# Attention probabilities turned by VectorE and a pass through DRAM in place of TensorE transposes

**Profile.** One profiled execution on the slowest core, in us unless ns is written; L12 is line 12 of the kernel. 1 busy time (PEld: TensorE's weight loads), 2 busy tenths in 40 slices (PEclk: granted clock), 3 DMA queues, 4 the chain that ended last, 5 costly groups with the idle time before them and its releaser, 6 DMA issues.

```text
span 1735.9 us, 23571 instructions
## 1 busy us (share of the span) xinstructions
PE 1728.5 (100%) x8004; PEld 1444.6 (83%) x8004; DVE 1252.6 (72%) x2413; ACT 511.5 (29%) x871; POOL 579.7 (33%) x596
## 2 busy tenths in 40 slices
PE   9999999999999999999999999999999999999998
PEld 8888888888888888888888888888888888888887
DVE  6777868676777868689876677667766776677673
ACT  4334334233334334234322222222222222222221
POOL 3645565463645565561221012111211121112110
PEclk9999999999999999999999999999999999999999
DMA  8525263543525262554012021202120211021201
GB/s 282 176 87 184 77 204 97 169 139 127 175 85 184 76 205 96 176 201 157 25 49 74 25 72 48 72 24 72 48 72 24 72 48 72 24 72 48 72 0 49
DMA packets 102482, 172.00 MB, mean 99 GB/s; under 512 B 7218, under 2 KB 31026, under 8 KB 102452
## 3 DMA queue, kind: packets, MB, share of 16 engines
q1 hardware_dynamic: 101444, 168.73, 29.4%
q0 software_dynamic: 432, 1.84, 0.3%
q10 hardware_dynamic: 576, 1.05, 0.2%
HBM read 121.25 MB, written 50.34 MB: 99 GB/s over the span
## 4 chain that ended last, share of the span: by engine, by line
PE 99%; DVE 0%; DMA 0%; issue 0%; ACT 0%; POOLq 0%; POOL 0%
PE psum L493 43%; PE psum L1092 27%; PE psum L1106 27%; PE psum L528 2%; PE psum L535 0%; PE psum L619 0%; PE psum L621 0%; DMA wqT_raw<-wqT_in 0%; DVE bn L1249 0%; DVE stage L1245 0%; PE psum L615 0%; PE psum L603 0%; PE psum L1074 0%; DVE wq_lo L967 0%; ACT wq_hi L713 0%
## 5 line engine op out<-in xcount | busy, mean ns | idle before, releaser
L1092 PE MATMUL psum<-x1T_hi,weights 128*128 128x512 f32 x1024 | 398.9, 390 | 0.0
L1092 PE MATMUL psum<-x1T_lo,weights 128*128 128x512 f32 x1024 | 398.4, 389 | 0.0
L1106 PE MATMUL psum<-w2t,hid_hi 128*128 128x512 f32 x1024 | 398.4, 389 | 0.0
L1106 PE MATMUL psum<-w2t,hid_lo 128*128 128x512 f32 x1024 | 398.4, 389 | 0.0
L1144 ACT ACTIVATE hid<-psum,b_col 128x512 f32<-128x512 f32 x256 | 176.7, 690 | 705.7 <-PE psum L1092 705.7
L1237 DVE CAST hid_hi<-hid 128x512 fp32r<-128x512 f32 x240 | 117.1, 488 | 237.9 <-ACT hid L1144 237.0
L1092 PEld LDWEIGHTS psum<-x1T_hi,weights 128*128 128x128 f32 x1024 | 192.4, 188 | 40.3 <-DVE weights L258 0.4
L1106 PEld LDWEIGHTS psum<-w2t,hid_lo 128*128 128x128 f32 x1024 | 192.2, 188 | 40.0
L1106 PEld LDWEIGHTS psum<-w2t,hid_hi 128*128 128x128 f32 x1024 | 192.1, 188 | 40.2 <-issue 0.2
L1092 PEld LDWEIGHTS psum<-x1T_lo,weights 128*128 128x128 f32 x1024 | 192.1, 188 | 39.6
L1181 POOL TENSOR_TENSOR var_eps<-mean_var,pool_const 128x1 f32<-128x1 f32 x64 | 21.8, 340 | 558.4 <-DVE mean_var L1253 558.4
(11 more groups left out here) (113 smaller groups left out, 2729.8 us busy)
## 6 DMA issues: line engine op xcount, KB each, us to landing
v_rows<-v SPq DMA_DIRECT2D x64, 256.0 KB, 3.4
v_prev<-v_rows SPq DMA_DIRECT2D x64, 256.0 KB, 2.7
v_next<-v_rows SPq DMA_DIRECT2D x64, 256.0 KB, 3.0
rows<-x_in SPq DMA_DIRECT2D x64, 256.0 KB, 4.1
x_scratch<-rows SPq DMA_DIRECT2D x64, 256.0 KB, 2.0
stage<-x_scratch SPq DMA_DIRECT2D x16, 1024.0 KB, 5.4
stage<-xT_in SPq DMA_DIRECT2D x30, 512.0 KB, 5.2
out<-stage SPq DMA_DIRECT2D x15, 1024.0 KB, 4.2
```

Of the source, the lines that this page charges most:

```text
L1092: mm = pe.matmul(main_ps[f % 2], w1t[:, d, f * P:(f + 1) * P], part[:, u, d, :], start=(d == 0 and part is x1T_hi), stop=(d == KD - 1 and ...
L1106: mm = pe.matmul(out_ps[t], part[:, f % 4, t * P:(t + 1) * P], w2t[:, f, :], start=(f == 0 and part is hid_hi), stop=(f == KF - 1 and part ...
```

**Timings so far.**

| what | value |
|---|---|
| time, median of 3 runs | 1738.33 us (1737.61 to 1739.33) |
| time of the profiled execution | 1737.75 us |
| span of the profiled execution | 1735.9 us |
| granted TensorE clock, share of full speed | 1.0 |
| TensorE matmuls (PE) busy | 1728.5 us, 100% |
| TensorE weight loads (PEld) busy | 1444.6 us, 83% |
| VectorE (DVE) busy | 1252.6 us, 72% |
| ScalarE (ACT) busy | 511.5 us, 29% |
| GpSimd (POOL) busy | 579.7 us, 33% |
| share of the DMA engines, main queue | 29.4% |

**Computes.**

```python
def attention(x, W_qkv, b_qkv, W_vconv):              # x: (8, 1024, 512)
    q, k, v = jnp.split(x @ W_qkv + b_qkv, 3, axis=-1)
    scores = jnp.einsum('bid,bjd->bij', q, k) * (1.0 / np.sqrt(d))
    A = softmax(where(tril(ones), scores, -inf))
    w0, w1, w2 = (W_vconv[:, 0], W_vconv[:, 1], W_vconv[:, 2])
    C = w0 * v_prev + w1 * v + w2 * v_next             # v shifted by one row each way
    out = jnp.einsum('bij,bjc->bic', A, C)
    return out - diagonal(A)[:, :, None] * (w2 * v_next)

x = layernorm(x + attention(x, ...))
x = layernorm(x + mlp(x))
```

**Change tried.** Tiles 0, 1 and 7 (in the last batch 0, 1, 5, 6 and 7) still go by TensorE. For the others ScalarE writes the exponential with the columns of the tile regrouped in quarters of 32, VectorE transposes the tile in place in blocks of 32 by 32, four stores put it into DRAM so that one load of contiguous rows brings it back with the blocks exchanged between partitions, and ScalarE and VectorE make the high and low parts from that copy in SBUF. The last of the four stores waits for the values of tile i-2, whose turned probabilities lie in the same buffer. The load of tile i-1 is issued in step `it`, the store of tile `it` at the end of it, ahead of the last shift of v in step 4. ScalarE makes the high part behind the exponential of the next tile, for tile 6 ahead of it. Besides, c of tile 5 is made in step 4 and not in step 5, and the loads of the next batch's x and the row scales of tile 3 are moved.

```diff
@@ -45,7 +45,7 @@
 LEAD = 3
 C_Y = {0: 0, 4: 3}
-C_AT = (2, 5, 6, 7)
+C_AT = {2: 2, 4: 5, 6: 6, 7: 7}
 V_EARLY = 3
@@ -56,7 +56,7 @@
 NWQ = 4
-X_AT = (1, 2, 3, 4)
+X_AT = (2, 3)
 LAG = 2
 LAST_LAG = 3
 TR_AT = 10
...
@@ -84,8 +83,11 @@
 MAIN_USE = {name: n for n, name in enumerate(main_bank_order())}
 MAIN_PER = len(MAIN_USE) // 2
-TR_USE = {name: n for n, name in enumerate((i, g) for i in range(NT) for g in range(i // 4 + 1))}
-TR_PER = len(TR_USE) // 2
+FIRST_TURN = 2
+NTURN = NT - 1 - FIRST_TURN
+ON_PE_LAST = 5
+Q = 32
+NQ = P // Q
 def main_use(name):
@@ -93,8 +95,33 @@
     return MAIN_USE[name] % 2, MAIN_USE[name] // 2
-def tr_use(name):
-    return TR_USE[name] % 2, TR_USE[name] // 2
+def on_pe(i, last):
+    return i < FIRST_TURN or i >= (ON_PE_LAST if last else NT - 1)
+def tr_groups(i):
+    return [(0, i)] if i < FIRST_TURN else [(0, 0), (1, 1)]
+def tr_use(b, i, last):
+    return b * 2 + (0 if i < FIRST_TURN else i - ON_PE_LAST + 1 if last else 1)
+def quads(tile, n):
+    return tile.rearrange("p (g k q) -> p k g q", g=NQ, k=n, q=Q)
+def blocks(tile, n):
+    return tile.rearrange("p (k g q) -> p k g q", g=NQ, k=n, q=Q)
+def turn_use(b, i):
+    return b * NTURN + i - FIRST_TURN + 1
 def score_spans(it):
...
@@ -384,10 +419,34 @@
                     sp.wait_ge(rest_ready, b * NT + i - 4)
                 if i:
                     load_shifted(b, i - 1, 1, v_next, next_landed)
-                if i == NT - 1:
-                    sp.wait_ge(rest_ready, b * NT + i - 3)
-                    load_shifted(b, i, 1, v_next, next_landed)
+            def last_shift(b):
+                sp.wait_ge(rest_ready, b * NT + NT - 4)
+                load_shifted(b, NT - 1, 1, v_next, next_landed)
+            def p_view(i):
+                n = (i + 1) * P
+                return p_turned[i % 2, 0:P * n].rearrange("(r j g m) -> g j r m", r=NQ, j=Q, g=NQ)
+            def store_p(b, i):
+                sp.wait_ge(p_turns, turn_use(b, i))
+                n = (i + 1) * P
+                for g in range(NQ):
+                    if g == NQ - 1:
+                        wait_full(sp, b, ("av", i - 2))
+                    sp.dma_start(p_view(i)[g], probs[g * Q:(g + 1) * Q, i % 2, 0:n].rearrange(
+                        "j (r m) -> j r m", r=NQ)).then_inc(p_stored, 16)
+            def load_p(b, i):
+                sp.wait_ge(p_stored, turn_use(b, i) * (NQ * 16))
+                sp.wait_ge(p_split, turn_use(b, i) * (NQ * 16))
+                n = (i + 1) * P
+                sp.dma_start(pT_raw[:, 0:n],
+                             p_turned[i % 2, 0:P * n].rearrange("(p n) -> p n", p=P)).then_inc(p_landed, 16)
             def batch(b, last):
@@ -413,9 +472,19 @@
                         sp.wait_ge(abs_summed, 2 * B)
                         x1_chunk = x1_dram.rearrange("(c t p) d -> c p t d", p=P, t=CT)
                         sp.dma_start(x1[:, 0], x1_chunk[0]).then_inc(x1_loaded[0], 16)
+                    if it == NT // 2:
+                        load_p(b, it - 1)
+                        if not last:
+                            for c in range(2, NXC):
+                                load_xT(b + 1, c)
                     if it + LEAD < NT:
                         store_v(b, it + LEAD)
+                    if it != NT // 2 and it >= 1 and not on_pe(it - 1, last):
+                        load_p(b, it - 1)
+                    if it + LEAD < NT:
                         shifts(b, it + LEAD)
+                    if not last and it in X_AT:
+                        load_xT(b + 1, X_AT.index(it))
                     if it >= 4:
                         load_rows(b, it)
                     if last and it == NT - 2:
@@ -426,8 +495,10 @@
                             sp.dma_start(w1_raw[:, :, f], w1_view[:, :, f]).then_inc(w1_loaded[q], 16)
                     if it >= 3:
                         store(b, it - 3)
-                    if not last and it in X_AT:
-                        load_xT(b + 1, X_AT.index(it))
+                    if not on_pe(it, last):
+                        store_p(b, it)
+                    if it == NT // 2:
+                        last_shift(b)
                 if last:
                     sp.wait_ge(score_full[(NT - 1) % 2], B * (NT // 2))
@@ -517,13 +588,12 @@
                 product(main_ps[s], [(r[:, d, t], w[:, d, :]) for d in range(KD) for w, r in (
                     (wv_hi, xT_hi), (wv_hi, xT_lo), (wv_lo, xT_hi))]).then_inc(main_full[s], 1)
-            def transposes(b, i):
+            def transposes(b, i, last):
                 pe.wait_ge(probs_ready, b * NT + i + 1)
-                for g in range(i // 4 + 1):
-                    s, k = tr_use((i, g))
-                    pe.wait_ge(tr_taken[s], b * TR_PER + k + FREE)
+                for g, s in tr_groups(i):
+                    pe.wait_ge(tr_taken[s], tr_use(b, i, last) + FREE)
                     for j in range(4 * g, min(4 * g + 4, i + 1)):
                         mm = pe.transpose(tr_ps[s][:, (j % 4) * P:(j % 4 + 1) * P],
                                           probs[:, i % 2, j * P:(j + 1) * P], identity[:])
@@ -545,6 +615,9 @@
                 if it % 2 == 1:
                     pe.wait_ge(xT_ready, b * NXC + it * P // XC + 1)
+                if it >= 2:
+                    pe.wait_ge(probs_ready, b * NT + it - 1)
                 q = slice(it % (NT // 2) * P, (it % (NT // 2) + 1) * P)
                 ps = score_ps[it % 2][:, score_at(it):]
                 for a, z in score_spans(it):
@@ -552,12 +625,14 @@
                         (yT_hi, xT_hi), (yT_hi, xT_lo), (yT_lo, xT_hi))])
                 mm.then_inc(score_full[it % 2], 1)
-            def values(b, i):
+            def values(b, i, last):
                 s = main_free(b, ("av", i))
-                for g in range(i // 4 + 1):
-                    t, k = tr_use((i, g))
-                    pe.wait_ge(tr_taken[t], b * TR_PER + k + 1 + FREE)
+                if on_pe(i, last):
+                    for _, t in tr_groups(i):
+                        pe.wait_ge(tr_taken[t], tr_use(b, i, last) + 1 + FREE)
+                else:
+                    pe.wait_ge(p_split, (turn_use(b, i) + 1) * (NQ * 16))
                 pe.wait_ge(c_ready, b * NT + i + 1)
                 product(main_ps[s], [(p[:, i % 2, j * P:(j + 1) * P], c[:, j, :]) for j in range(i + 1)
                                      for p, c in ((pT_hi, c_hi), (pT_hi, c_lo), (pT_lo, c_hi))]).then_inc(
@@ -571,16 +646,16 @@
                         y_half(b, it // (NT // 2))
                     if it + LEAD < NT:
                         v_tile(b, it + LEAD)
-                    if it >= 1:
-                        transposes(b, it - 1)
+                    if it >= 1 and on_pe(it - 1, last):
+                        transposes(b, it - 1, last)
                     if it == 0:
                         first_scores(b)
                     else:
                         scores(b, it)
                     if it >= 2:
-                        values(b, it - 2)
-                transposes(b, NT - 1)
-                values(b, NT - 2)
+                        values(b, it - 2, last)
+                transposes(b, NT - 1, last)
+                values(b, NT - 2, last)
                 if last:
...
@@ -639,6 +714,8 @@
             def batch(b, last):
                 for it in range(NT):
+                    if it == NT // 2:
+                        scale_diag(b, it - 1)
                     if it % (NT // 2) == 0:
                         for e in range(KD):
                             name = ("y", it // (NT // 2), e)
@@ -656,20 +733,26 @@
                                 c_high(b, C_Y[it] + 1)
                             if name == ("y", 1, 1):
                                 sum_abs(b, 1)
-                    if it >= 1:
-                        probs_hi(b, it - 1)
+                    if it >= 1 and (it == NT - 1 or on_pe(it - 1, last)):
+                        probs_hi(b, it - 1, last)
+                    if it >= 1 and it != NT // 2:
                         scale_diag(b, it - 1)
                     act.wait_ge(max_ready, b * NT + it + 1)
                     a, n = score_at(it), (it + 1) * P
-                    act.activation(probs[:, it % 2, 0:n], score_ps[it % 2][:, a:a + n], ACT.Exp,
-                                   scale=-1.0, bias=neg_max[:, it:it + 1],
+                    p, ps = probs[:, it % 2, 0:n], score_ps[it % 2][:, a:a + n]
+                    if not on_pe(it, last):
+                        p, ps = quads(p, it + 1), blocks(ps, it + 1)
+                    act.activation(p, ps, ACT.Exp, scale=-1.0, bias=neg_max[:, it:it + 1],
                                    accum_out=row_sum[:, it:it + 1]).then_inc(probs_ready, 1)
+                    if it >= 1 and not (it == NT - 1 or on_pe(it - 1, last)):
+                        probs_hi(b, it - 1, last)
                     if it == 2:
                         sum_abs(b, 0)
                     if it in C_AT:
```

(87 more changed lines are left out.)

**Effect.** Change in run time: +3.0%.

The changed kernel takes 1789.72 us (median of 4 runs, 1787.14 to 1792.34) against 1738.44 us before: a ratio of 1.0295, 95% interval 1.0282 to 1.0308, so some 51 us slower. The profiled execution spans 1785.8 us against 1735.9 us.

What follows compares the result with a forecast made beforehand. The prediction took TensorE to bound the kernel: 1738.3 us, less 20.6 us for removed transposes, plus 4 us of waiting at tile 6, gave 1722 us, range 1716 to 1736.

Steps and rivals of the forecast that it cites:

- TensorE bounds the kernel, and 187 transposes of 0.11 us are 20.6 us.: 187 of 288 TensorE transposes are removed, about 0.11 us each, taking 20.6 us off the path.
- Tiles 2 to 5 have whole score and value stages ahead of their use; tile 6 is the tight one.: Turned copies of tiles 2 to 5 have ample time before use; only tile 6's round trip is tight.
- Tile 6: the mechanism: Tile 7's exponential issues behind tile 6's high part; TensorE loses some 0.6 us in each of seven batches, 4 us.
- VectorE, 72% busy over the span, takes the added work.: VectorE has room for the added work of some 6 us a batch, done beside TensorE.
- The slower case that was named: Small store pieces make store and load some 4.7 us each: about 4.5 us lost a batch, 1750 us; slower 0.13.

**Why the prediction was wrong.**

The prediction was 1722 us, 16 us faster; the kernel takes 1790 us, 51 us slower. The main cause: at the second y phase of every batch ScalarE and VectorE, each in its fixed order, stand at the turned copy of tile 2 and then at the scales of tile 3, while TensorE waits for them to empty y's PSUM banks. That is 34.1 us of waiting in eight batches, and some 17 us more because TensorE then runs in part at 1.2 GHz (a mean granted clock of 0.66 to 0.84 over the 8.8 us behind each wait). With tile 2's parts moved into the y phase and tile 3's scales behind it, the same work and transfers took 1761.6 us, 28 us less, and the wait was 0.6 us. It did not give back all 51 us, because the waits for probabilities grew from 15.8 to 25.4 us, with some 11 us of lower clock behind those for tile 7.

- **"TensorE bounds the kernel, and 187 transposes of 0.11 us are 20.6 us."** No run measured this term by itself. The eight transposes of tile 7 and the two matmuls behind them agree with its price: from 319.17 to 320.34 is 1.17 us, less a pitch of 0.23 us is 0.94 us, 0.12 us each. With the term, the waits and the lower clock, the span adds up to 1783.6 us of 1785.8 us. The bound held only while nothing else came to hold TensorE.
- **"Tiles 2 to 5 have whole score and value stages ahead of their use; tile 6 is the tight one."** This is the step that failed. It compared the landing with the use on TensorE: in one batch tile 2 landed at 271.16 and its values started at 290.15, 19 us later (4.3 us of them the wait itself). But the first instruction to wait for a landing is not the matmul, it is ScalarE's high part, and that stood ahead of y's evictions: ScalarE idled 2.9 us for the landing, then VectorE and ScalarE went through 3.5 us of other work, and the first of y's evictions began at 274.67. Two PSUM banks were all that lay between. In the last batch, which has no tile 6 by DRAM, the wait was 4.0 us as well.
- **The clock was left out.** Before, the granted clock was 1.00 throughout the attention. Behind the 4.3 us wait of one batch it was 0.50 for 4.4 us, and over the eight batches the waits at y cost about half as much again, 17 us on 34 us. The length of a wait alone did not tell what followed: behind one of 2.1 us the clock stayed at 1.00, behind one of 1.9 us, with tile 2's parts behind the whole y phase, it was 0.64 over 4.7 us, and behind one of 3.2 us, with tile 2's parts inside the y phase, it was 1.00. The Trainium skill, "TensorE: Matmul & The Clock Gate", section "What's actually happening", has the clock of an array that was idle at 1.2 GHz; the trace agrees, with a pitch of 0.43 us for 512 columns behind the wait against 0.23 us ahead of it.
- **Tile 6: the mechanism was right, the size was off.** ScalarE's order did hold tile 7's exponential behind tile 6's copy. The prediction had 0.6 us in each of seven batches, 4 us; measured were 1.5 to 3.5 us in each, 13.8 us. In one batch the turn ended at 309.93, 7.1 us before TensorE was through with the values of tile 5, where 8.1 us was put; the store took 3.4 us and the load 3.1 us, where 2.7 us each was put; and VectorE took up tile 7's row maxima only at 315.28, though the scores had ended at about 313. With tile 6 back on TensorE alone, TensorE's waits for probabilities fell from 15.8 to 8.2 us and not further.
- **"VectorE, 72% busy over the span, takes the added work."** It failed by where the work falls. From tile 4's row maxima to tile 7's VectorE had been busy for 21.0 of 24.8 us (85%); with tile 2's parts moved into the y phase, tile 3's scales behind it and tile 6 back on TensorE, it was busy for 26.4 of 27.7 us (95%), and took up tile 7's row maxima 2.9 us after the scores had ended. That kernel still took 1750.1 us, 10.5 us more than the kernel before on the same chip, although it keeps 138 transposes off TensorE, 15 us by the same price; TensorE waited 17.8 us for probabilities and 3.5 us for low parts. In the stretch the turns of tiles 4 and 5 took 0.83 and 0.96 us, and their low parts 1.51 and 2.04 us where they had taken 0.88 and 1.01 us. The low part now reads two operands from SBUF, where it had read one from PSUM. The 768 columns of tile 5 took 2.04 us there, having begun while a product of GpSimd ran until 294.99; in the changed kernel the same size took 1.02 us, having begun 0.2 us before such a product ended. Products for c show the same in that stretch, 1.77 us beside GpSimd and 0.68 us without it, but that was so in the kernel before. The Trainium skill, "SBUF — State Buffer", section "SBUF: two separate sides", says that a VectorE instruction with two SBUF inputs and a GpSimd one that reads SBUF share a port pair as an exclusive lock, so that one waits for the other to end. The trace agrees with that: the three long ones end 0.55 to 0.82 us after the GpSimd product during which they began. That VectorE's load makes the rest of the loss is read from the trace; no run took it away, or told the turns from the dearer low parts.
- **The slower case that was named**, store and load at 4.7 us each, is not what happened. The store of tile 2 took 4.0 us and that of tile 6 3.4 us with its waits, the loads 2.4 and 3.1 us; it was mostly the place of their consumers that cost the time.

Of the 51 us, then, 28 were given back by the order at the y phase and a further 11 by tile 6 on TensorE (1761.6 to 1750.1 us); the last 12 or so remain, and by the trace they stand with VectorE. Holding tile 2's copy until after the whole y phase was no cure: the wait at y fell from 34.1 to 19.9 us, and to nothing with tile 3's scales held as well, but the single copy buffer kept the load of tile 3, and all behind it in the queue of SyncE, and 25 to 27 us of waiting came up ahead of tile 4's values (1811.7 and 1779.6 us).

**What to carry to other kernels.**

Work taken off a saturated engine is a gain only if no in-order engine that feeds it is made to stand: for each new wait, look at the next instructions behind it in that queue, above all those that empty PSUM, and compare the landing with them and not with the final use. Read the slack of a helper engine in the stretch where the work is added, not over the span. And where one buffer ties two round trips together, moving the consumer of one delays the start of the next.

**What the runs showed of the hardware.**

A VectorE block transpose of 128 by 896 took 1.10 us and of 128 by 512 0.70 us, the same as 32 by 512 elsewhere in the kernel. The four stores of tile 2, in pieces of 384 bytes, took 3.8 us to land in the median, those of tile 3, in pieces of 512 bytes, 4.3 us, and those of tile 6, in pieces of 896 bytes, 2.0 us, so the smaller pieces alone don't set it. In one batch the DMA engines were 73% busy during the store of tile 2 and 72% during that of tile 3, each beside a load of x, and 54% during that of tile 6; no run shows whether that made the difference. In the view of DMA issues (KB each, median us to landing):

```profile
p_turned<-probs SPq DMA_DIRECT2D x28, 112.0 KB, 2.0
...
p_turned<-probs SPq DMA_DIRECT2D x32, 64.0 KB, 4.3
...
p_turned<-probs SPq DMA_DIRECT2D x32, 48.0 KB, 3.8
```
